# A one-hot of 13 x 128 columns by one comparison with a repeated table, or by 13 with a value per partition

## What was changed

A copied column and 13 comparisons.

The places of the block, one for each partition and column of edges, are first copied from `pA` (two bytes, with a stride of the number of blocks) into `pcol`, 128 x 13 in fp32. `ohp` is then written by 13 `tensor_scalar` comparisons of the fp16 row `qiota` (0, 1, 2, ...) with one column of `pcol` as a value per partition. Before, one `tensor_tensor` compared the repeated fp32 table `cols` with the broadcast places. The wait for `ohs`, which now takes in the copy as well, stands ahead of the 13 comparisons; it stood behind the one.

```diff
+        pcol = sb("pcol", [P, T])
...
             def prepare(i):
 
+                v.tensor_copy(pcol[:, :].unsqueeze(2), pA[:, :, ds(i, 1)]).then_inc(ohs_ready, 1)
                 v.tensor_tensor(ohs, sA[:, :, ds(i, 1)].to_broadcast([P, T, S]),
                                 cols[:, 0:S].unsqueeze(1).to_broadcast([P, T, S]), ALU.is_equal).then_inc(ohs_ready, 1)
-                v.tensor_tensor(ohp, pA[:, :, ds(i, 1)].to_broadcast([P, T, P]),
-                                cols[:, :].unsqueeze(1).to_broadcast([P, T, P]), ALU.is_equal).then_inc(passed, 1)
-                dve.wait_ge(ohs_ready, i + 1)
+                dve.wait_ge(ohs_ready, 2 * i + 2)
+                for t in range(T):
+                    v.tensor_scalar(ohp[:, t, :], qiota[:, 0:P], pcol[:, t:t + 1], None, ALU.is_equal).then_inc(passed, 1)
                 v.tensor_tensor(rhs, ohs.unsqueeze(3).to_broadcast([P, T, S, V]),
                                 meta6[:, :, :, ds(i, 1)].rearrange("p t v a -> p t (v a)").unsqueeze(2).to_broadcast(
                                     [P, T, S, V]), ALU.mult).then_inc(rhs_ready, 1)
```

## What the kernel has to compute

```python
xn = _layernorm(x, axis=-1)
# graph part: a weighted sum of neighbours
support = jnp.matmul(xn, weight)
msgs = edge_weight[:, None] * support[dst]
gnn = jax.ops.segment_sum(msgs, src, num_segments=x.shape[0])
x = x + gnn + mix(xn)              # linear attention, two layer norms, an MLP
x = x + ffn(_layernorm(x))         # top-k of the nodes by a learned weight, MLP, put back
```

## Where the time went without the edit

| | |
|---|---|
| median of three runs | 4130.01 us |
| the profiled execution | 4134.45 us |
| its span | 4132.7 us |
| mean granted TensorE clock | 0.867 |
| busy share: PE, DVE, POOL, ACT | 75%, 68%, 54%, 35% |
| steps of blocks (first to last `prepare`) | 704 to 2518 us |

### Its profile

One profiled execution on the slowest core, in us unless ns is written; L12 is line 12 of the kernel. 1 busy time (PEld: TensorE's weight loads), 2 busy tenths in 40 slices (PEclk: granted clock), 3 DMA queues, 4 the chain that ended last, 5 costly groups with the idle time before them and its releaser, 6 DMA issues. The chain is left out here.

```text
span 4132.7 us, 81572 instructions
## 1 busy us (share of the span) xinstructions
PE 3114.4 (75%) x18330; PEld 2306.7 (56%) x18330; DVE 2823.9 (68%) x6896; ACT 1444.9 (35%) x3472; POOL 2231.1 (54%) x2303
## 2 busy tenths in 40 slices
PE   4656564999997877778777665999999991007998
PEld 2323332777775665656655444777777771006887
DVE  6555566666666888888887443999999998641111
ACT  3333331666664333333333333333333334002222
POOL 1333331777775444444455766777777771173222
PEclk7777777999998888888888777999999996558999
DMA  6555552889997555555555666888888881052111
GB/s 189 164 197 168 192 163 83 287 307 310 305 311 255 176 180 182 175 185 178 179 183 189 216 210 211 275 279 276 280 275 280 278 280 58 32 181 78 53 53 43
DMA packets 423667, 818.24 MB, mean 198 GB/s; under 512 B 46187, under 2 KB 197863, under 8 KB 423464
## 3 DMA queue, kind: packets, MB, share of 16 engines
q1 hardware_dynamic: 342280, 553.59, 43.4%
q0 software_dynamic: 81184, 262.84, 16.9%
HBM read 460.09 MB, written 356.17 MB: 198 GB/s over the span
## 5 line engine op out<-in xcount | busy, mean ns | idle before, releaser
L672 POOL DMA_INDIRECT sorted_rows<-rowbuf,posu x896 | 1111.2, 1240 | 814.2 <-ACT rowbuf L1203 565.2
L1050 PE MATMUL ps<-rowbuf,mainbuf 128*128 128x256 f32 x3584 | 844.4, 393 | 28.4 <-DVE mainbuf L1722 25.4
L1722 DVE TENSOR_SCALAR mainbuf<-cols,rowbuf 128x128 f32<-128x128 f32 x1792 | 809.3, 521 | 67.8 <-DMA rowbuf<-sorted_rows 57.3
L703 POOL TENSOR_TENSOR acc<-acc,node 128x256 f32 x896 | 676.6, 755 | 188.7 <-POOL acc L703 131.4
L1050 PEld LDWEIGHTS ps<-rowbuf,mainbuf 128*128 128x128 f32 x3584 | 618.4, 189 | 254.3 <-DVE mainbuf L1722 185.8
L921 PE MATMUL ps<-mainbuf 128*128 128x256 bf16 x5376 | 728.7, 286 | 25.4 <-ACT rowbuf L1203 17.6
L1203 ACT ACTIVATE rowbuf<-ps 128x512 f32<-128x512 f32 x896 | 525.6, 596 | 321.5 <-PE ps L921 308.8
L921 PEld LDWEIGHTS ps<-mainbuf 128*128 128x128 bf16 x5376 | 514.3, 102 | 182.8 <-ACT rowbuf L1203 58.4
L1278 ACT ACTIVATE node<-ps 128x512 f32<-128x512 f32 x448 | 267.6, 597 | 605.2 <-PE ps L1050 512.3
L814 PE MATMUL ps<-acc,mainbuf 128*128 128x512 f16 x416 | 147.5, 530 | 169.2 <-DVE acc L1380 161.8
L1548 DVE TENSOR_TENSOR mainbuf<-mainbuf,tabs 128x1092 bf16<-128x1092 bf16 x128 | 258.9, 2023 | 0.0
(11 more groups left out here) (311 smaller groups left out, 4478.7 us busy)
## 6 DMA issues: line engine op xcount, KB each, us to landing
rowbuf<-sorted_rows SPq DMA_DIRECT2D x448, 516.0 KB, 4.5
mainbuf<-slot_rows_in_window SPq DMA_DIRECT2D x128, 448.0 KB
acc<-bucket_rows SPq DMA_DIRECT2D x128, 416.0 KB, 6.1
sorted_rows<-node SPq DMA_DIRECT2D x105, 258.0 KB, 2.2
mainbuf<-support_rows SPq DMA_DIRECT2D x128, 192.0 KB
sorted_rows<-rowbuf,posu POOLq DMA_INDIRECT x994, 3.3
node<-in_x SPq DMA_DIRECT2D x104, 128.0 KB, 5.1
xn_transposed<-rowbuf SPq DMA_DIRECT2D x14, 896.0 KB, 6.9
```

The source lines that it names most:

```text
L672: g.indirect_dma_start(pairs_d, bass.IndirectOffsetOnAxis(posu[:, PC * k + c:PC * k + c + 1], 0), rowbuf[:, S * k + 2 * c:S * k + 2 * c + ...
L703: g.tensor_tensor(acc[:, ds(at, C)], acc[:, ds(at, C)], sums[:, k, h * C:(h + 1) * C], ALU.add).then_inc(acc_done, 1)
L1050: last = mm(ps[:, GRP + k, h * C:(h + 1) * C], ohw[:, k % 2, s * P:(s + 1) * P], rowbuf[:, BT * k + s, 0:C], start=t == 0, stop=t == 1)
L1722: v.tensor_scalar(ohw[:, k % 2, s * P:(s + 1) * P], cols[:, :], rowbuf[:, r, C + 1:C + 2], rowbuf[:, r, C:C + 1], ALU.is_equal, ALU.mult). ...
```

## Expected

VectorE was taken to pace only the 49 mixing steps; 0.49 us more in each makes 24 us, of which the residual wait can swallow up to 14, so 17 us was taken: 4147 us, range 4119 to 4180.

## On the chip

The kernel needs nearly the same time, 0.43% more.

| | before | after |
|---|---|---|
| median of 30 runs | 4136.07 us | 4158.6 us |
| ratio, with its 95% interval | | 1.0043 (1.0031 to 1.0055) |
| profiled execution: span | 4132.7 us | 4161.2 us |
| mean granted TensorE clock | 0.867 | 0.864 |
| instructions on VectorE | 6896 | 8560 |

A forecast was written before the change was run, and what follows sets the result against it.

The forecast's parts named there:

- the added work: Block preparation on VectorE in the 49 mixing steps: about 2.56 us, 0.49 more than before, 24 us over 49 steps.
- 13 short comparisons take as long as the long one, and a bit more: VectorE's block preparation: 13 comparisons starting 0.16 us apart, 2.08 us, replace one of 1664 columns taking 1.80 us.
- The copy costs 0.1 us, and the slot one-hot (the 14-wide table) must be waited for, 0.39 us: Ahead of the comparisons on VectorE: small copy about 0.1 us, slot one-hot with its end awaited 0.35 + 0.04 us.
- The wait for TensorE at the residual swallows part of it: VectorE's residual wait in the mixing steps, 0.29 us a step, can swallow up to 14 of the 24 us.
- The other steps add nothing: Blocks outside the 49 mixing steps: TensorE or GpSimd is busier there, so VectorE's addition finds room, adding nothing.
- Starts no closer than one comparison's length: Rival: comparisons start no closer than 0.24 us, a mixing step grows 1.5 us, 4204 us; no separate chance given.
- starts 0.11 us apart: Rival: closer comparison starts save 0.15 us a mixing step, giving 4123 us; no separate chance given.

## Looking back

### Why the prediction was right

**The main cause.** VectorE sets the pace in the 49 steps that carry the attention, norms and MLP of the mixing stage. There the preparation of a block became 0.58 us longer: the 13 comparisons take 0.33 us more than the one did, and the copy and the earlier wait add the rest. A step grew from 18.39 to 18.77 us: 0.38 x 49 = 19 us, against 18 us by the ratio of 1.0043. With the new form in those steps alone the kernel was 0.47% slower (0.32 to 0.61), and with the new form everywhere else it was 0.2% faster (0.05 to 0.37). The forecast was 4147 us from 4130, a ratio of 1.0041, closer than its terms: it sized the added work at 24 us and what a wait would swallow at 7, and 28 and 12 were measured. The two misses offset each other.

**"13 short comparisons take as long as the long one, and a bit more": right.** They were sized at 0.16 us from start to start, 2.08 us in all; they took 0.165 and 2.13, where the one of 1664 columns had taken 1.80. The step from the 0.18 us of 98 four-byte columns to 0.16 was an estimate without a row behind it, and it came out. The length of one, 273 ns, is not its price, since the next starts while it is under way. With 8 columns the starts were 0.135 us apart, so by these two a comparison costs 0.13 us before its first column. 13 of them pay that 13 times, 1.7 us, nearly the 1.80 us that the one comparison took in all. That a column then costs 0.25 ns, against at most 1.08 ns (1.80 us for 1664) in the one, doesn't make up for it.

**"The copy costs 0.1 us, and the slot one-hot (the 14-wide table) must be waited for, 0.39 us": right.** They measured 0.13 and 0.38. The preparation was forecast 0.49 us longer and was 0.58; most of the miss is the 13 comparisons and the copy, each sized a little low.

**"The wait for TensorE at the residual swallows part of it": the size came out near, the reasoning didn't.** The residual is the addition on VectorE that reads TensorE's result; VectorE waited 14.3 us for it over 49 steps. 7 us were to be taken off 24. Of the 28 us that came, 12 went (0.24 us a step) and about 2 came back in other places, leaving 19. But the prediction took that wait for slack that a longer VectorE step simply fills. With the copy and the early wait alone, 0.27 us more on VectorE, the wait stayed (0.23 us, and 0.29 in a second profile) and the step grew to 18.71 and 18.77 us: nearly the time of the whole change for half of its work. The wait comes from TensorE's clock. After some 4 us idle TensorE works at half its clock (0.50 in the profile's stretches) and comes back at one time or another of the step; where it is late, eight matmuls take 3.0 us in place of 2.2 or less, and VectorE waits about 0.5 us. Of 45 of the 49 steps 18 were late before and all 18 had a wait; with the copy and the early wait it was 22 or 23; with the whole change 23 were late by less (2.57 us for the eight), and none had a wait. None of the other steps had one. Why the number and the lateness change with the kernel was not tested. With 36 matmuls added in TensorE's gap the wait was 0.000 us in both kernels (the old form, and the one with the copy and the early wait), and the copy and the wait cost their bare 0.25 us. So of the 0.38 us that a step grew, no fixed share belongs to the comparisons: with the copy and the wait put in first, these took 0.32 to 0.38 us of it, and the comparisons, 0.31 us of VectorE's time, 0.06 or nothing.

**"The other steps add nothing": right in sum, with a side effect missed.** The steps with the q, k and v products took 11.59 us before and 11.58 after. The last steps, in which the other engines wait for GpSimd, became 0.17 us shorter (11.90 to 11.73 in the profiles). The new form did speed GpSimd's scatters up: one that started under the one long comparison took 2.23 us, one that starts under the 13 short ones takes 1.03, and all of them together went from 1111 to 1048 us. But that gain lies in steps that other engines pace. In the last steps the scatters took 8.78 us a step before and 8.79 after, so their shortening, and the 0.2% gained with the new form outside the mixing steps, stay unexplained.

**The two rivals named.** Starts no closer than one comparison's length (4204 us) and starts 0.11 us apart (4123 us) both fall to the measured 0.165 us from start to start.

Open: with the copy and the early wait alone the kernel measured 1.08% and 0.84% slower in two series, and the mixing steps account for only 0.38 to 0.45% of that; the largest other part stands behind the last block, in instructions that no edit touched. Not tried: the 13 comparisons without copy and early wait.

### What to carry to other kernels

Price a chain of short independent VectorE instructions by the distance of their starts, not by their durations, and take it from a neighbour in the trace: here 0.13 us plus 0.25 ns a column, so that cutting one instruction into 13 wins only if it saves over 1.6 us of columns. A wait of the pacing engine is slack only if what it waits for doesn't move with the step; ask first whether TensorE had just been idle and what clock the profile grants it. And test parts of a change alone before giving each its share: two parts of 0.27 and 0.31 us cost 0.32 and 0.06 in one order (0.38 and nothing by a second profile).

### What the runs showed of the hardware

- Independent `tensor_scalar` comparisons of two-byte data with a value per partition start 0.165 us apart at 128 columns and 0.135 at 8, while one lasts 273 and 243 ns in the profile.
- TensorE's granted clock fell to 0.50 (1.2 GHz) after some 4 us idle in the mixing steps, and was back at 1.00 at differing times of the step. With 36 matmuls in the gap it stayed at 1.00 in one step taken apart, in which 2.6 us of idle time were left, and its mean from 1340 to 2100 us was 0.96, against 0.87 before. The Trainium skill, "TensorE: Matmul & The Clock Gate", section on what's actually happening, says that the throttled state is the default and activity releases it; the trace agrees, with 0.50 after the gap and 1.00 where it was filled.
- A GpSimd scatter that started under a long `tensor_tensor` with both inputs in SBUF ended 0.86 us after it in the median, and took 2.23 us on average under the comparison of 1664 columns and 1.65 under the product before the change, 2.37 under the product after it, against 0.97 with VectorE idle. The 14 that started under the residual addition before the change, which has one input in PSUM, took 0.97 us with 0.33 us of it left. The Trainium skill, "SBUF — State Buffer", section on who interferes with whom, says that a VectorE instruction with two SBUF inputs contends with a GpSimd instruction that reads SBUF; the 2.23, 1.65 and 2.37 us agree. The same section names `tensor_scalar` in its two-port modes as one that locks GpSimd out. A scatter that started under one of the 13 short ones took 1.03 us; one of these lasts 0.27 us, so a longer hold could not show here.
